# Another order of the tokens in the columns of the first batch element: loads of 2 KB runs, and stores that follow it

### What is the reference?

```python
s0 = _dense(hidden_states, share_wi[0], share_wo[0])        # relu(x @ wi) @ wo; s1 and s2 alike
...
expert_out = out_a * wa + out_b * wb
gi = jnp.concatenate([expert_out[:, 0], s0[:, 0], s1[:, 0], s2[:, 0]], axis=-1)
g = jax.nn.softmax(jax.nn.relu(gi @ gate_w1) @ gate_w2, axis=-1)
out = expert_out * g[:, 0, None, None] + s0 * g[:, 1, None, None] + s1 * g[:, 2, None, None] + s2 * g[:, 3, None, None]
...
h = jax.nn.gelu(jnp.einsum('bnd,hd->bnh', x, fc1_w) + fc1_b, approximate=False)
shared = jnp.einsum('bnh,sh->bns', h, fc2_w) + fc2_b
expert_x = jnp.einsum('bnh,bph->bnp', h, We) + be[:, None, :]
```

### Which lines change?

Partition p of tile t of the first batch element held token t\*512 + j\*128 + p in its block j, each a run of 1 KB in memory. Now it holds token t\*512 + 4p + j, so that the two blocks of one transfer are a run of 2 KB. The transfers, their number and their bytes stay as they are. Column j\*128 + p of a tile is then token 4p + j, and the 16 stores of the first batch element write to those rows: the pieces stay 128 bytes, and the target has one more dimension. Column 0 of the first tile is still token 0.

```diff
-            x_rows = x.rearrange("b (n p) d -> p (b n) d", p=P)
+            x_rows = x[0].rearrange("(t p j) d -> p t j d", t=TB, p=P)
             for t in range(TB):
                 for h in range(2):
-                    sp.dma_start(nat_x[:, t, 2 * h:2 * h + 2, :], x_rows[:, 4 * t + 2 * h:4 * t + 2 * h + 2, :])\
+                    sp.dma_start(nat_x[:, t, 2 * h:2 * h + 2, :], x_rows[:, t, 2 * h:2 * h + 2, :])\
                         .then_inc(x_loaded[2 * t + h], 16)
...
             def store_blocks(n):
                 t, k = divmod(n, DK)
-                dst = out[0, t * T:(t + 1) * T, :].rearrange("(j i) (k q c) -> i j k q c", i=Q, k=DK, q=NQ)
+                dst = out[0, t * T:(t + 1) * T, :].rearrange("(b i j) (k q c) -> i j b k q c", b=NQ, i=Q, k=DK, q=NQ)
                 sp.wait_ge(y_back, n + 1)
                 for q in range(NQ):
-                    src = half(t, k)[q * Q:(q + 1) * Q, :].rearrange("i (j c) -> i j c", c=Q)
-                    sp.dma_start(dst[:, :, k, q, :], src).then_inc(out_stored, 16)
+                    src = half(t, k)[q * Q:(q + 1) * Q, :].rearrange("i (j b c) -> i j b c", b=NQ, c=Q)
+                    sp.dma_start(dst[:, :, :, k, q, :], src).then_inc(out_stored, 16)
```

### Where does the old version spend its time?

One profiled execution on the slowest core, in us unless ns is written; L12 is line 12 of the kernel. 1 busy time (PEld: TensorE's weight loads), 2 busy tenths in 40 slices (PEclk: granted clock), 3 DMA queues, 4 the chain that ended last, 5 costly groups with the idle time before them and its releaser, 6 DMA issues.

```text
span 504.6 us, 6930 instructions
## 1 busy us (share of the span) xinstructions
PE 499.2 (99%) x2257; PEld 414.8 (82%) x2257; DVE 344.2 (68%) x540; ACT 258.3 (51%) x443; POOL 213.4 (42%) x238
## 2 busy tenths in 40 slices
PE   8999999999999999999999999999999999999997
PEld 7788888888888888888888888888888888888886
DVE  3998665566566666575576556767757567897884
ACT  5655434532434555444443244465555469886642
POOL 3986034530024445544552001575777663575000
PEclk9999999999999999999999999999999999999999
DMA  6856201232322443333112013416442331000057
GB/s 197 186 165 206 83 21 43 96 71 63 75 95 78 110 125 79 110 82 98 52 51 54 0 45 123 127 62 205 130 133 76 104 127 62 0 2 0 1 86 166
DMA packets 77416, 45.31 MB, mean 90 GB/s; under 512 B 50500, under 2 KB 68932, under 8 KB 77380
## 3 DMA queue, kind: packets, MB, share of 16 engines
q1 hardware_dynamic: 74852, 44.21, 30.7%
q10 hardware_dynamic: 2528, 0.66, 0.6%
HBM read 31.47 MB, written 13.37 MB: 89 GB/s over the span
## 4 chain that ended last, share of the span: by engine, by line
PE 99%; ACT 0%; issue 0%; DVE 0%; DVEq 0%; POOL 0%; POOLq 0%
PE out_ps L712 17%; PE out_ps L714 17%; PE out_ps L713 17%; PE up_ps L712 15%; PE up_ps L714 15%; PE up_ps L713 15%; PE up_ps L903 1%; PE out_ps L805 1%; PE out_ps L804 1%; PE out_ps L802 1%; PE out_ps L726 0%; PE up_ps L742 0%; PE up_ps L747 0%; PE up_ps L755 0%; ACT x_hi L1103 0%
## 5 line engine op out<-in xcount | busy, mean ns | idle before, releaser
L983 ACT ACTIVATE hid_hi<-up_ps 128x512 fp32r<-128x512 f32 x159 | 95.4, 600 | 126.2 <-DVE up_ps L1259 93.8
L598 POOL TENSOR_TENSOR wu_lo<-stage_up,wu_hi 128x896 fp32r<-128x896 f32 x32 | 68.4, 2137 | 195.3 <-ACT wu_hi L993 195.3
L712 PE MATMUL out_ps<-hid_hi,wd_hi 128*128 128x512 f32 x368 | 143.7, 390 | 0.0
L713 PE MATMUL out_ps<-hid_lo,wd_hi 128*128 128x512 f32 x368 | 143.2, 389 | 0.0
L714 PE MATMUL out_ps<-hid_hi,wd_lo 128*128 128x512 f32 x368 | 143.2, 389 | 0.0
L1259 DVE TENSOR_TENSOR up_ps<-up_ps,u 128x512 f32<-128x512 f32 x141 | 98.3, 698 | 55.4 <-PE up_ps L714 51.4
L712 PE MATMUL up_ps<-x_hi,wu_hi 128*128 128x512 f32 x329 | 128.2, 390 | 0.0
L713 PE MATMUL up_ps<-x_lo,wu_hi 128*128 128x512 f32 x329 | 128.1, 389 | 0.0
L714 PE MATMUL up_ps<-x_hi,wu_lo 128*128 128x512 f32 x329 | 128.0, 389 | 0.0
L1267 DVE SCALAR_TENSOR_TENSOR hid_lo<-up_ps,hid_hi 128x512 fp32r<-128x512 f32 x159 | 108.5, 684 | 23.2 <-ACT hid_hi L983 23.1
L712 PEld LDWEIGHTS out_ps<-hid_hi,wd_hi 128*128 128x128 f32 x368 | 69.1, 188 | 14.5 <-DVE hid_lo L1267 0.5
(11 more groups left out here) (142 smaller groups left out, 379.3 us busy)
## 6 DMA issues: line engine op xcount, KB each, us to landing
held_share<-spill SPq DMA_DIRECT2D x12, 512.0 KB, 2.7
stage_up<-in_L_cond_expert_wi_dram SPq DMA_DIRECT2D x32, 128.0 KB, 2.8
stage_dn<-in_L_cond_expert_wo_dram SPq DMA_DIRECT2D x16, 256.0 KB, 3.1
stage_dn<-in_L_cond_share_wo_dram SPq DMA_DIRECT2D x12, 256.0 KB, 3.9
back<-held_share SPq DMA_DIRECT2D x12, 256.0 KB, 3.7
stage_up<-in_L_cond_share_wi_dram SPq DMA_DIRECT2D x22, 128.0 KB, 3.2
spill<-held_share SPq DMA_DIRECT2D x6, 256.0 KB, 3.7
mix<-in_x_dram SPq DMA_DIRECT2D x4, 256.0 KB, 3.0
```

Of the source, the lines that this page charges most:

```text
L598: pool.tensor_tensor(wu_lo[:, j, :, :], stage_up[:, j, 1:8, :], wu_hi[:, j, :, :].bitcast(f32), ALU.subtract).then_inc(wu_ready, 1)
L712: pe.matmul(ps, hi_w, hi_m, start=start, stop=False, skip_group_check=True)
L713: pe.matmul(ps, hi_w, lo_m, start=False, stop=False, skip_group_check=True)
L983: act.activation(dst, src, ACT.Relu).then_inc(hi_done, 1)
```

### What were the times without the change?

| what | value |
|---|---|
| median of three runs | 506.52 us (506.2 to 506.67) |
| profiled execution, its time | 506.41 us |
| profiled execution, its span | 504.6 us |
| PE (TensorE matmul) busy | 499.2 us, 99% |
| DVE (VectorE) busy | 344.2 us, 68% |
| ACT (ScalarE) busy | 258.3 us, 51% |
| POOL (GpSimd) busy | 213.4 us, 42% |
| chain that ended last | PE 99% |
| granted TensorE clock | 9 tenths or more in all 40 slices |
| loads of the first batch element | 4 transfers of 256 KB, 3.0 us from issue to landing (median) |

### What happened to the run time?

The kernel needs nearly the same time, 0.13% more.

The changed kernel takes 507.02 us (median of 21 runs, 506.22 to 507.57), the kernel before 506.22 us (median of 21 runs beside it, 506.08 to 506.67). The medians differ by 0.80 us (0.16%). Taken over all runs the ratio is 1.0013, with a 95% interval of 1.0007 to 1.0018: the change makes the kernel slower, by 0.35 to 0.9 us. The profiled execution took 507.06 us, its span is 505.2 us, against 504.6 us.

A forecast was written before the change was run, and what follows sets the result against it. The prediction took TensorE to bound the kernel, busy 499.2 of 504.6 us. From 506.5 us it took 0.35 us for the start and added nothing for the stores, giving about 506.2 us, range 505.5 to 507.0 us.

The forecast's parts named there:

- the way to end slower that the prediction named: Final stores: four-dimensional stores take 0.3 us more each to issue, eight 2.4 us longer, about 507.6 us; slower chance 0.12.
- slightly dearer issues: End of the kernel: stores cost SyncE slightly more to issue for the additional dimension, which fits its idle gaps.
- 1.17 us of SyncE's slack: Near the end: SyncE finishes eight stores at 497.10 us and starts its next ones at 498.27 us.
- The second gap of 0.84 us: End of SyncE's queue: another free stretch, 500.24 to 501.08 us, said to help absorb dearer issues.
- four-dimensional: First batch element's stores: their target was said to gain a dimension, making each issue slightly dearer, at worst 0.3 us.
- The gain at the start: First 9 us: sooner weights and a shorter second-tile wait, worth at most 0.7 us, half of it expected, 0.35 us.
- the weights land sooner: Before the first real matmul at 6.12 us: x takes less transfer time, so weights arrive sooner, 0.5 us at most.
- x itself lands sooner: Kernel start: fewer and longer pieces, 2 KB for 1 KB, should land 1 MB somewhat sooner.
- TensorE bounds the body: Whole kernel: TensorE is busy 499.2 of 504.6 us, and the chain of waits ending last is 99% TensorE.
- it turns the first tile without a wait: Kernel start: warming matmuls occupy TensorE until 3.9 us, and its transposes follow without waiting for the first tile.
- An earlier first tile: Kernel start: the first tile of x landing sooner was said to buy nothing by itself.

### Why was the prediction wrong?

The forecast was 506.2 us, 0.3 us less than before, in a range of 505.5 to 507.0 us; measured were 507.02 us against 506.22 us, 0.13% slower (interval 0.07% to 0.18%). The time lies outside the range by a hair, but the direction was wrong too. That a change within 0.2% was given the chance of 0.72 fits the size and not the mechanism: what happened is the way to end slower that the prediction named, only smaller.

**The main cause.** Each store of the first batch element takes SyncE 0.63 us to issue instead of 0.50 us (medians of 16), and SyncE issues them one after the other, with the load of x1 between the first eight and the last eight. The last one is out at 498.77 us instead of 497.10 us, and its pieces of 128 bytes are still under way when the stores of the second batch element come, which end the kernel: from the first addition of the last rows to the end it takes 5.04 us instead of 4.24 us. Four runs show it. The new stores with the old loads took 507.32 us against 506.31 us. The old stores with the old loads, only held back until about 492.0 us, took 507.26 us against 506.33 us, so lateness alone is enough. The new form without its last four stores took 506.11 us against 506.33 us, so twelve stores of the dear form, the last of them out at 494.55 us, cost nothing. The new loads with the old stores took 506.18 us against 506.31 us, so the loads have no part in the loss.

**The step that failed: slightly dearer issues were said to fit into 1.17 us of SyncE's slack.** The prediction looked at the last eight stores only, held against the time in which SyncE had nothing to issue before the last tile, and so its sum put their price at nothing. The first eight stand on the same queue, and they alone took 1.28 us more (5.40 us for 4.12 us); the last eight took another 0.49 us (6.75 us for 6.26 us). The load of x1 between the two groups took 0.10 us more (0.56 us for 0.46 us). Together that is 1.87 us against 1.17 us of room, and SyncE was late by the 0.7 us that are left. The way to end slower that it named, dearer issues, had the right mechanism but counted only eight of them at a guessed 0.3 us each; measured were sixteen at 0.13 us in the median (629 less 496 ns). The time it gave for this, 507.6 us, does not follow from its own terms either: 506.2 + 1.2 is 507.4 us.

**The second gap of 0.84 us was no full cushion.** The prediction also counted the time between SyncE's stores of the last tile and the first row store. SyncE's four stores of the last tile took 2.29 us for 1.97 us, and it came to the first row store at 501.15 us. The first row addition started at 500.16 us, and before, the store followed its addition by 0.72 us (501.08 less 500.36), so 500.88 us was possible: 0.27 us were lost on the queue. The rest of the 0.8 us is not SyncE's issuing: ScalarE's and SyncE's last stores of 128 KB took 2.9 and 3.1 us to land instead of 2.5 and 2.4 us, behind pieces of 128 bytes that in the kernel before had already gone. With four of the stores moved to ScalarE, SyncE was in time, yet its last store of 128 KB and ScalarE's took 2.8 and 3.2 us, since ScalarE had issued as late as 498.04 us. Slack of an issuing queue does not count what its late transfers do to those of others.

**The new stores were taken for four-dimensional.** In the built program the target of each has 128x4x32 elements, where it had 32x16x32 before: the builder merges 32 groups of four neighbouring rows into 128. The number of dimensions did not rise, the issue became dearer all the same. With the 16 pieces of a partition written to 16 neighbouring rows the target has 512 rows of 32 elements, and an issue takes 0.63 us too. Which property of the merged target makes it dearer is open.

**The gain at the start, put at 0.35 us, stands in the traces but not clear of noise in the times.** One part came as described: the first weights were cast at 5.37 us instead of 5.58 us and the first real matmul started 0.20 us sooner. The second tile then made TensorE wait 0.45 us instead of 0.21 us, and at 10.11 us the same matmul starts in both kernels; by the second step the changed kernel was 0.32 us ahead again (15.58 us for 15.90 us). One pair of executions decides little here. Over the eight kernels that were profiled, once each, TensorE reached this place at 15.28 to 15.85 us in the four with the new loads and at 15.88 to 16.23 us in the four with the old ones, 0.46 us apart in the mean. The times agree in direction: the new loads with the old stores took 0.13 us less than before, and the new stores cost 1.01 us with the old loads (507.32 us for 506.31 us) and 0.80 us with the new ones. A gain of 0.13 to 0.21 us, which follows from them, is smaller than their intervals. So this term is not shown to have failed, and what there was of it hid some of the loss. Of its reasons, that the weights land sooner has the traces on its side (their first cast started at 5.25 to 5.37 us with the new loads, at 5.28 to 5.72 us with the old ones); that x itself lands sooner is not: the median from issue to landing was 3.2 to 3.6 us in the four kernels with the new loads and 3.0 to 3.8 us in the four with the old ones.

**What held.** TensorE bounds the body: between 20 and 480 us both traces have it busy the whole time, 460.00 us of 460. What did not hold in every execution is that it turns the first tile without a wait: it waited 0.59 us for the second half of that tile in the kernel that writes to neighbouring rows, and 1.05 us in the one with the old stores held back, both with the old loads. An earlier first tile could have bought time there; the account that it buys nothing was right for the one execution from which it was read.

### What carries over to other kernels?

Slack on an issuing queue has to be counted over every issue that stands in front of the gap, not over the last group: sixteen issues dearer by 0.13 us crossed a gap of 1.17 us that one group of eight seemed to leave free. When output of one part is stored while the last part computes, ask when its last piece is out, since small pieces that are still under way when the final stores come lengthen the end (from 4.24 to 5.04 us here), whichever queue issued them. And look at the form that the builder makes of a rearranged target before pricing it; a form with the same bytes and pieces can take longer to issue.

### What did the runs show that was not expected?

An issue of 64 KB in 512 pieces of 128 bytes takes 0.50 us in the form 32x16x32 and 0.63 us in the forms 128x4x32 and 512x1x32, with no difference between the latter two (629 and 628 ns). These are the elements of the target; the source has 32x16x32 in all three.

Early in the kernel, one subtraction on VectorE with both operands in SBUF took 1.15 us in the kernel before and 0.79 us in the changed one. A GpSimd instruction overlapped it for 0.60 us (11.88 to 12.48 us) there, and for 0.24 us (11.90 to 12.14 us) here. The kernel before, 11 to 13 us:

```profile
11.17 1.31 POOL L604 TENSOR_TENSOR wd_lo<-stage_dn,wd_hi 128x512 fp32r<-128x512 f32 x1
...
11.88 1.15 DVE L1444 TENSOR_TENSOR back<-mix 128x512 f32<-128x512 f32 x1
```

The changed kernel, 10.8 to 12.7 us:

```profile
10.84 1.30 POOL L606 TENSOR_TENSOR wd_lo<-stage_dn,wd_hi 128x512 fp32r<-128x512 f32 x1 [0.31 <-ACT wd_hi L1004]
...
11.90 0.79 DVE L1446 TENSOR_TENSOR back<-mix 128x512 f32<-128x512 f32 x1
```

The Trainium skill, "GPSIMD Engine Reference", section "1. Specifications", names contention for SBUF between GpSimd and VectorE instructions with two SBUF inputs; the traces agree: 0.36 us more at 0.36 us more overlap in this pair, and in the six other kernels 1.11 us at an overlap of 0.55 us in one and 0.78 us at 0.23 or 0.24 us in five. TensorE's weight load then waited 0.46 us before the matmul at 14.40 us in the kernel before and had no such wait in the changed one, which is why it stood 0.32 us ahead there (the first up projection of the next step at 15.58 us for 15.90 us). The two rows of TensorE, before and after:

```profile
15.90 0.39 PE L712 MATMUL up_ps<-x_hi,wu_hi 128*128 128x512 f32 x1
```

```profile
15.58 0.39 PE L714 MATMUL up_ps<-x_hi,wu_hi 128*128 128x512 f32 x1
```

This shorter subtraction is no sure gain of the loads: in two kernels with the old loads it took 0.78 us too. These two still reached the second step later (15.88 and 16.02 us) than any with the new loads.

The loads, too, changed their price of issuing with their form, and in the other direction: an x load with runs of 2 KB took SyncE 0.41 to 0.42 us in the median of four, in all four kernels that have it, and one with runs of 1 KB took 0.45 to 0.46 us.
